# Three dense phases of a four-layer kernel: biases as three bf16 rows in one product, ternary weights and first input norms made one phase earlier

### What is the reference?

```python
# dense tail of the first layer (h: the Mamba output)
h = _ln(h + x, ln1_w, ln1_b)
f = jnp.einsum('bld,ed->ble', h, ffn_w1) + ffn_b1
f = jnp.where(f >= 0, f, SLOPE * f)
f = jnp.einsum('ble,de->bld', f, ffn_w2) + ffn_b2
return _ln(f + h, ln2_w, ln2_b)
...
# ternary layer
gamma = jnp.mean(jnp.abs(W))
Wq = jnp.clip(jnp.round(W / (gamma + EPS)), -1.0, 1.0)
...
h = jax.nn.relu(jnp.einsum('bsd,fd->bsf', x, Wq1) + b1)
out = jnp.einsum('bsf,df->bsd', h, Wq2) + b2
...
# projections of the attention
q = embedded @ Wq.T + bq
k = embedded @ Wk.T + bk
v = embedded @ Wv.T + bv
...
# how the layers are chained
x = x + _layernorm(_L0_attn_ref(_layernorm(x), ...))
x = x + _layernorm(_L0_ffn_ref(_layernorm(x), ...))
x = x + _layernorm(_L1_attn_ref(_layernorm(x), ...))
```

### What does the change do?

The bias arrives as three equal rows. At the start of each of the three phases GpSimd splits it into three bf16 parts, keeps one part in each row (by a product with a column of the identity), and TensorE adds it as one bf16 product of three rows with ones; TensorE waits for these rows before its first transposes. The sums of absolute values, their sum over partitions and the ternary weights of bit move into tail: ScalarE's part behind chunk 0, TensorE's and the bounds behind chunk 1, VectorE's behind chunks 4 and 5. The input norms of chunks 0 and 1 of bit and of project are made by the phase before (`FirstNorm`), on VectorE ahead of the norms of its last chunk; the phase itself starts with transposes of these, and its counters are advanced to match.

```diff
+class BiasRows:
+    OPS = 9
...
+    def make(self, pool, bias):
+        tt, (high, mid, low) = self.nc.gpsimd.tensor_tensor, self.part
+        own = Order(pool, self.own)
+        own.done(self.nc.gpsimd.memset(self.ones[:], 1.0))
+        own.done(self.nc.gpsimd.tensor_copy(high[:], bias[:]))
+        own.done(tt(self.rest[:], bias[:], high[:], ALU.subtract))
+        own.done(self.nc.gpsimd.tensor_copy(mid[:], self.rest[:]))
+        own.done(tt(low[:], self.rest[:], mid[:], ALU.subtract))
+        for k, part in enumerate(self.part):
+            own.done(tt(part[:], part[:], self.ident[0:SPLIT, k:k + 1].broadcast_to([SPLIT, DM]), ALU.mult))
+        own.done(tt(self.rows[:], high[:], mid[:], ALU.add))
+        tt(self.rows[:], self.rows[:], low[:], ALU.add).then_inc(self.ready, 1)
...
+    def add(self, out, stop=True):
+        return self.nc.tensor.matmul(out, self.ones[:], self.rows[:], start=False, stop=stop)
+class FirstNorm:
...
+    def begin(self, dve):
+        for c in range(2):
+            self.norms[c].begin(Order(dve, self.order[c]), lambda t: self.X[:, tok(c, t), :])
+    def power(self, pool, half):
+        for c in range(2):
+            self.norms[c].power(pool, half, 0)
+    def scale(self, dve):
+        for c in range(2):
+            self.norms[c].scale(dve, 0, lambda t: self.n[:, c, t, :], lambda t: self.X[:, tok(c, t), :]
+                                ).then_inc(self.done, 1)
...
@@ feed_forward, GpSimd
                 wait_past(pool, w_ready, N_LOADS)
+                bias.make(pool, b2)
...
+                def first_power(c, b):
+                    if isinstance(c, int) and c == NCH - 1:
+                        first.power(pool, half)
...
@@ feed_forward, ScalarE
-                if not tail:
-                    nc.scalar.activation(below[:], w1[:].rearrange("p k e -> p (k e)"), ACT.Abs,
-                                         accum_out=gamma[:, 0:1]).then_inc(abs_ready, 1)
...
+                def sizes(c, b):
+                    if isinstance(c, int) and c == 0:
+                        act.wait_ge(fetched, 16 * len(next_tiles))
+                        for q, w in enumerate(bit_w):
+                            wait_past(act, abs_ready, q)
+                            nc.scalar.activation(below[:], w[:].rearrange("p k e -> p (k e)"), ACT.Abs,
+                                                 accum_out=gamma[:, q:q + 1]).then_inc(abs_ready, 1)
...
@@ feed_forward, VectorE
+                def ternary_weights(c, b):
+                    if isinstance(c, int) and c == 1:
+                        dve.wait_ge(sum_ready, 1)
...
+                    elif isinstance(c, int) and c in (4, 5):
+                        q = c - 4
+                        flat = bit_w[q][:].rearrange("p k e -> p (k e)")
+                        setup.done(nc.vector.tensor_scalar(below[:], flat, bound[:, 1, q:q + 1], None, ALU.is_lt))
+                        setup.done(nc.vector.scalar_tensor_tensor(ternary[q][:].rearrange("p k e -> p (k e)"), flat,
+                                                                  bound[:, 0, q:q + 1], below[:], ALU.is_gt,
+                                                                  ALU.subtract))
+                def first_norm(c, b):
+                    if isinstance(c, int) and c == NCH - 1:
+                        dve.wait_ge(f_used, 3)
+                        first.begin(dve)
+                        first.scale(dve)
                 def in_begin(c, b):
-                    norm_in.begin(Order(dve, v_in, c * Norm.ORDERS), lambda t: X[:, tok(c, t), :])
+                    if tail or before(c, 2):
+                        norm_in.begin(Order(dve, v_in, c * Norm.ORDERS), lambda t: X[:, tok(c, t), :])
...
                     staged(dve, [(IN, in_begin), (OUT, out_begin), (IN, in_scale), (OUT, out_scale),
-                                 (DOWN, mid_begin), (UP, leak), (DOWN, mid_scale)])
+                                 (DOWN, first_norm), (DOWN, mid_begin), (UP, leak), (DOWN, mid_scale),
+                                 (OUT, ternary_weights)])
...
                     staged(dve, [(IN, in_begin), (OUT, out_begin), (UP, low_h), (IN, in_scale), (OUT, out_scale),
-                                 (UP, low_f)])
+                                 (DOWN, first_norm), (UP, low_f)])
...
@@ feed_forward, TensorE
-                pe.wait_ge(const_ready, 2)
-                if not tail:
-                    pe.wait_ge(abs_ready, 2)
-                    nc.tensor.matmul(bank[TB][:, 0:2], ones[:], gamma[:], start=True, stop=True).then_inc(sum_ready, 1)
-                    pe.wait_ge(q_ready, 1)
+                pe.wait_ge(bias.ready, 1)
+                def total_sizes(c, b):
+                    if isinstance(c, int) and c == 1:
+                        pe.wait_ge(const_ready, 2)
+                        pe.wait_ge(abs_ready, 2)
+                        nc.tensor.matmul(bank[TB][:, 0:2], ones[:], gamma[:], start=True, stop=True).then_inc(sum_ready, 1)
+                        pe.wait_ge(setup_own, 1)
...
-                        nc.tensor.matmul(out[:, 0:DM], ones[0:1, :], b2[:], start=False,
-                                         stop=True).then_inc(down_ready, 1)
+                        bias.add(out[:, 0:DM]).then_inc(down_ready, 1)
...
@@ project
+                bias.make(pool, v_b)
...
-                    norm.begin(own, lambda t: X[:, tok(c, t), :])
-                    if before(c, 2):
-                        dve.wait_ge(nT_ps, c - 1)
+                    if not before(c, 2):
+                        return
+                    norm.begin(own, lambda t: X[:, tok(c, t), :])
+                    dve.wait_ge(nT_ps, c - 1)
...
-                pe.wait_ge(const_ready, 2)
+                pe.wait_ge(bias.ready, 1)
...
-                        nc.tensor.matmul(out, ones[:], v_b[:], start=False, stop=True).then_inc(v_ps, 1)
+                        bias.add(out).then_inc(v_ps, 1)
```

More of the change, by code:

```diff
@@ L616, in ffn_shapes, with __init__, sb @@
 def ffn_shapes(hidden):
-    return [("w1", [P, KD, hidden]), ("w2", [P, hidden // P, DM]), ("b1", [P, hidden // P]), ("b2", [1, DM])]
+    return [("w1", [P, KD, hidden]), ("w2", [P, hidden // P, DM]), ("b1", [P, hidden // P]), ("b2", [SPLIT, DM])]
+class BiasRows:
+    OPS = 9
+    def __init__(self, nc, ctx, sem, name, ident):
+        def sb(part, dt):
+            return ctx.enter_context(nc.sbuf_tensor(f"{name}_bias_{part}", [SPLIT, DM], dt))
+        self.nc, self.ident = nc, ident
+        self.part = [sb(part, BF16) for part in ("high", "mid", "low")]
+        self.rest, self.rows = sb("rest", F32), sb("rows", BF16)
+        self.ones = ctx.enter_context(nc.sbuf_tensor(f"{name}_bias_ones", [SPLIT, P], BF16))
+        self.own, self.ready = sem(f"{name}_bias_own"), sem(f"{name}_bias_ready")
+    def make(self, pool, bias):
[10 more added lines that the diff above has]
+        tt(self.rows[:], self.rows[:], low[:], ALU.add).then_inc(self.ready, 1)
+        own.close(self.OPS)
+    def add(self, out, stop=True):
+        return self.nc.tensor.matmul(out, self.ones[:], self.rows[:], start=False, stop=stop)
@@ new lines, with __init__ @@
+class FirstNorm:
+    def __init__(self, nc, ctx, sem, name, eps, n, X):
+        self.norms = [Norm(nc, ctx, sem, f"{name}_first{c}", eps) for c in range(2)]
+        self.order = [sem(f"{name}_first_order{c}") for c in range(2)]
+        self.done, self.n, self.X = sem(f"{name}_first_done"), n, X
+    def begin(self, dve):
[8 more added lines that the diff above has]
+                                ).then_inc(self.done, 1)
@@ L623, in fetch, with feed_forward @@
         sp.dma_start(tile[:], a[src]).then_inc(fetched, 16)
-def feed_forward(nc, sem, X, ident, a, name, hidden, tail, own_tiles, next_tiles):
+def feed_forward(nc, sem, X, ident, a, name, hidden, tail, own_tiles, next_tiles, n, next_n, bit_hidden, ternary):
     NM = hidden // P
@@ L638, in feed_forward @@
         w1, w2, b1, b2 = (tile for tile, _ in own_tiles)
-        ones = sb("ones", [P, P])
         half = sb("half", [P, TPC])
-        n = sb("n", [P, 2, TPC, DM])
+        bias = BiasRows(nc, ctx, sem, name, ident)
         if tail:
@@ L645, in feed_forward @@
         else:
-            w1_t, w2_t = sb("w1_t", [P, KD, hidden], F32R), sb("w2_t", [P, NM, DM], F32R)
+            w1_t, w2_t = ternary
             hT_part = {x: sb(f"hT_{x}", [P, 2, KD, CH], F32R) for x in ("high", "low")}
@@ L653, in feed_forward @@
         norm_out = Norm(nc, ctx, sem, f"{name}_out", LN_EPS)
+        first = FirstNorm(nc, ctx, sem, name, LN_EPS, next_n, X)
         if tail:
@@ L658, in feed_forward @@
             x = sb("x", [P, 2, TPC, DM])
-        else:
+            ones = sb("ones", [P, P])
             gamma = sb("gamma", [P, 2])
             bound = sb("bound", [P, 2, 2])
-            below = sb("below", [P, KD * hidden])
+            below = sb("below", [P, KD * bit_hidden])
+            bit_w = [tile for tile, _ in next_tiles[:2]]
```

(96 more changed lines are left out.)

### What did one profiled run look like?

One profiled execution on the slowest core, in us unless ns is written; L12 is line 12 of the kernel. 1 busy time (PEld: TensorE's weight loads), 2 busy tenths in 40 slices (PEclk: granted clock), 3 DMA queues, 4 the chain that ended last, 5 costly groups with the idle time before them and its releaser, 6 DMA issues. The chain is left out here.

```text
span 5201.7 us, 85692 instructions
## 1 busy us (share of the span) xinstructions
PE 4534.0 (87%) x22194; PEld 2196.2 (42%) x22194; DVE 4337.5 (83%) x7543; ACT 3565.6 (69%) x7770; POOL 1501.7 (29%) x2055
## 2 busy tenths in 40 slices
PE   6888888768778999999899999998999998399998
PEld 2333333335564233333333333333333333388887
DVE  4999999966555999999999999999999997465654
ACT  4555555522443899899999999998989998344443
POOL 3666666633001011111111111111111111444432
PEclk8999999999788899999999999999999999699999
DMA  3444444420004011011101110111001100312121
GB/s 121 132 131 130 131 129 131 135 83 23 7 10 111 2 15 15 2 16 16 16 1 16 16 16 2 15 16 16 11 7 16 15 3 1 93 56 71 57 63 52
DMA packets 201609, 246.37 MB, mean 47 GB/s; under 512 B 82979, under 2 KB 112550, under 8 KB 197686
## 3 DMA queue, kind: packets, MB, share of 16 engines
q1 hardware_dynamic: 198118, 234.55, 17.8%
q10 hardware_dynamic: 3024, 6.34, 0.4%
HBM read 219.07 MB, written 21.76 MB: 46 GB/s over the span
## 5 line engine op out<-in xcount | busy, mean ns | idle before, releaser
L1445 DVE TENSOR_REDUCE a_neg_c<-a_S 128x1 f32<-128x512 f32 x4096 | 2486.8, 677 | 61.4 <-PE a_S L1491 57.5
L1429 ACT ACTIVATE a_prob<-a_B 128x512 f32<-128x512 f32 x2304 | 1347.4, 616 | 164.1 <-PE a_B L1504 156.0
L1491 PE MATMUL a_S<-a_k,a_q 96*128 96x512 bf16 x4096 | 1257.3, 390 | 213.1 <-ACT a_S L1416 159.5
L1416 ACT ACTIVATE a_S<-a_S,a_neg_c 128x512 f32<-128x512 f32 x1792 | 1214.8, 678 | 97.3 <-DVE a_neg_c L1445 91.0
L1504 PE MATMUL a_B<-a_q,a_k 99*128 99x512 bf16 x2304 | 840.1, 386 | 42.0 <-ACT a_prob L1429 18.0
L1491 PEld LDWEIGHTS a_S<-a_k,a_q 96*128 96x128 bf16 x4096 | 352.4, 99 | 997.2 <-ACT a_S L1416 689.4
L1378 POOL TENSOR_TENSOR a_kept<-a_prob,a_keep 128x128 f32<-128x128 f32 x512 | 231.0, 454 | 1871.5 <-ACT a_prob L1429 1867.4
L400 DVE TENSOR_TENSOR_SCAN m_h<-m_dA,m_h_end,m_dBx 128x512 f32<-128x512 f32 x512 | 625.0, 1261 | 33.8 <-PE m_Y L499 20.8
L253 POOL TENSOR_TENSOR m_h<-m_h,m_crep 128x1024 f32<-128x1024 f32 x256 | 602.5, 2353 | 37.8 <-POOL m_h_end L249 1.9
L499 PE MATMUL m_Y<-m_h,ident 128*128 128x512 f32 x1024 | 504.4, 627 | 100.1 <-POOL m_h L253 100.0
L340 ACT ACTIVATE m_dA<-m_dt,m_a_neg 128x512 f32<-128x512 f32 x512 | 334.7, 713 | 220.4 <-DVE m_h L400 217.1
(11 more groups left out here) (327 smaller groups left out, 6221.8 us busy)
## 6 DMA issues: line engine op xcount, KB each, us to landing
m_brep<-bc_states SPq DMA_DIRECT2D x256, 256.0 KB, 3.2
m_crep<-bc_states SPq DMA_DIRECT2D x256, 256.0 KB, 3.2
x_cw<-expert_weights SPq DMA_DIRECT2D x128, 256.0 KB, 3.2
parts<-p_parts SPq DMA_DIRECT2D x48, 256.0 KB, 2.5
a_q<-parts SPq DMA_DIRECT2D x96, 128.0 KB, 6.2
a_k<-parts SPq DMA_DIRECT2D x96, 128.0 KB, 6.9
X<-in_L_attn_x SPq DMA_DIRECT2D x4, 1024.0 KB, 10.9
tail_x<-in_x_tiles SPq DMA_DIRECT2D x8, 512.0 KB, 3.9
```

What stands on the lines that cost most here:

```text
L1416: nc.scalar.activation(ps, ps, ACT.Exp, bias=neg_c[:, b, i, c:c + 1], accum_out=sums_c[:, b, i, c:c + 1]).then_inc(low_summed, 1)
L1429: nc.scalar.activation(prob[:, x % RING], ring_bank("block", x)[:], ACT.Exp).then_inc(prob_ready, 1)
L1445: nc.vector.tensor_reduce(neg_c[:, b, i, c:c + 1], S[S_BANK[x]][:], AX.X, ALU.max, negate=True).then_inc(unit_max, 1)
L1491: nc.tensor.matmul(S[S_BANK[x]][:], q[0:QK_ROWS, b, i * P:(i + 1) * P], k[0:QK_ROWS, b, c * KC:(c + 1) * KC], start=True, stop=True).then_ ...
```

### How fast was the old version?

| | |
|---|---|
| time, median of 3 runs | 5207.12 us (5206.3 to 5209.12) |
| the profiled execution, its time / its span | 5203.4 us / 5201.7 us |
| mean granted TensorE clock, share of full speed | 0.957 |
| busy share of the span | TensorE 87%, VectorE 83%, ScalarE 69%, GpSimd 29% |
| tail: stretch of its products | about 1122 to 1292 us |
| TensorE busy in 1200 to 1290 us (last part of tail) | 9.4 to 10.0 us of each 10 us but one with 8.5 |
| bit: stretch of its products | about 1328 to 1526 us |
| project: stretch of its products | about 1540 to 1660 us |

### Faster or slower?

The edit saved 0.71% of the run time.

The kernel after takes 5169.59 us (median, 5167.88 to 5172.16), the kernel before on the same chip 5206.71 us (5204.57 to 5209.12): a ratio of 0.9929 with a 95% interval of 0.9912 to 0.9946, 37.1 us less. The profiled execution has a span of 5167.6 us against 5201.7 us.

The account below looks back on a forecast made before the run. TensorE was taken to bound the three phases. Terms -49 (products) + 3 (VectorE) - 12 (bit start) + 5 and 2 (tail, project starts) + 3 (sum wait) + 2 (moved work) = -46 us: 5161 us, between 5144 and 5178.

Parts of the forecast that it names:

- The products: Tail, bit and project: 32 bias adds a phase, 22.2, 23.8 and 22.4 us, become 6.4 us each; 49 us saved in all.
- the forecast's 3 us for VectorE: Project: VectorE, busy 8.7 of 10 us, has little room and may hold back 3 us of the saving.
- The start of bit: Start of bit to transposes: about 20 us with ternary weights becomes an 8 us wait for bias rows; 12 us saved.
- The starts of tail and project: Making rows takes 8 us ahead of tail's first root, about 5 us lost; replaces project's first norm, about 2 us lost.
- The sum over partitions in tail: Within tail: the sum makes TensorE wait once, about 3 us lost.
- ternary work and first norms "go to a VectorE with idle time, perhaps 2 us lost": Within tail: 7 us of ternary work and 8 us of first norms move onto VectorE; perhaps 2 us lost.
- The reason for slower that the prediction named: Small GpSimd operations cost 2.34 us, starts wait 24 us, only half of 49 us arrives: about 5230 us; slower, chance 0.03.

### Why the prediction came near

The main cause of the 37.1 us is the bias product. With the bf16 rows put into the kernel before and nothing moved, the time fell from 5204.37 to 5168.70 us and the three dense phases by 30.8 us. With the work moved and the float32 product kept, they fell by 9.4 us, 12.7 us in a second execution. Added one after the other, the rows gave 30.8 us of the phases, the ternary work moved into tail a further 5.0 us, and the early first norms 3 to 5 us. In the whole time only the rows show: with the ternary work moved as well, without the norms, the kernel took 5170.87 us beside the 5168.70 us. The forecast of 5161 us, a sum of -46 us, was in the right place, but in part by luck: the products were taken 9 us too large, the work on VectorE 11 us too small, and a gain of about 12 us in bit was not in the sum at all.

- **The products: right in mechanism, too large by 9 us.** The prediction took two float32 passes as 0.69 to 0.74 us of the path, from their busy time, and a bf16 product as 0.2 us: 49 us in three phases, of which VectorE would hold back 3 us. Counted from start to start, a bias product in tail held TensorE 0.63 us and now holds it 0.21 us; a token tile became 0.41 us shorter in tail, 0.42 us in bit (2.71 to 2.29 us, both with the work moved) and 0.41 us in project (1.68 to 1.27 us). That is 13 us a phase, 40 us in all. The estimate of 0.2 us held; the mis-sized part is the old product, whose busy time runs on under the next one. In project about 2 us came back at the end, where the last product is followed by 5.5 us in place of 3.3 us: VectorE works on there for 0.3 us, where before it ended 1.4 us ahead of that product. That is much as the forecast's 3 us for VectorE had it.
- **The start of bit: right.** The forecast put a wait for the rows in the place of the ternary weights, 8 us for 20 us: 12 us saved. Measured were 11.1 us (first transposes 17.4 us into the phase before, 6.3 us after). Both readings were too long, and the errors cancelled. The ten GpSimd operations of the rows took 0.20 to 0.66 us each.
- **The starts of tail and project: right.** Forecast 5 and 2 us lost to the making of the rows, measured 5.4 us up to tail's first down product and 1.6 us. Of the 5.4 us, 3.9 us lie before the first transposes; behind them the clock was half for longer (0.83 granted in 1131 to 1140 us, where before it was 1.00 in 1128 to 1136 us). That these waits are on the path was shown by making the rows behind the first roots: the three phases became a further 15.9 us shorter, and the time was 5144.66 us.
- **The sum over partitions in tail: right as a wait.** Forecast 3 us; TensorE waited 3.05 us. That chunk took 4.2 us longer, in part because the down product behind the wait ran at half clock: its first eight passes lasted 3.43 us, where they take 1.99 us at full clock.
- **The step that failed: ternary work and first norms "go to a VectorE with idle time, perhaps 2 us lost".** It cost about 11 us in tail, 9.2 us behind the last product and 2.2 us in the last chunk, and 1.2 us more at the end of bit. VectorE had idle time on average over tail (busy for 102.6 of 170 us before), but not at its end, where after the last product only the chain of VectorE and GpSimd counts. The two first norms stand in VectorE's order ahead of the norms of the last chunk, so all of their 6.6 us lengthen the end of tail; without them this end shrank from 25.9 to 19.3 us. It was 16.7 us before, and 18.0 us with the rows alone and nothing moved. The remaining 1.3 us and the 2.2 us of the last chunk came with the moved ternary work, whose last steps collide with GpSimd's products (4.28 us in place of 2.34 us) and make VectorE late: in the last chunk TensorE waited 2.05 us in place of 1.50 us for it and then ran at half clock. These parts depend on each other: with the float32 product kept and everything moved, the end of tail was 25.9 us too, and the last chunk no longer than the others.
- **Missing from the prediction: the clock in bit.** From its first transposes to its last product bit became 25.6 us shorter, of which the products are 13.4 us. The rest, 12 us, goes with the clock, but for about 1 us by which TensorE's waits for VectorE became shorter: the mean granted clock over that stretch rose from 0.89 to 0.95 of full speed. Before, the down products of six of the eight chunks began at 1.2 GHz, mostly after a wait of 3.0 us for VectorE; after, those of seven began at 2.4 GHz, mostly after a wait of 2.85 us. The length of the wait does not decide this: with the float32 product kept the wait is 2.85 us too, and the clock stays at 0.89 to 0.90. In the kernel after without the first norms, waits of 2.84 us were followed by 1.2 GHz in three chunks and by 2.4 GHz in two. The rows alone left the clock at 0.90, both parts together gave 0.95 and 0.97 in two executions, and the two variants of the whole change (without the first norms, or with the rows made later) 0.92. What decides it is open, and so is why the full gain came only with both parts; of the kernels with the rows, only the kernel after was profiled twice.

By phase: tail -13.2 (products) + 5.4 (start) + 4.2 (sum over partitions) + 2.2 (last chunk) + 9.2 (end) = +7.8 us, measured +7.7; bit -13.4 (products) - 12.2 (mostly clock) - 11.1 (start) + 1.2 (end) = -35.5 us; project -14.4 (products and what runs between them) + 1.6 (start) + 2.2 (end) = -10.6 us, measured -10.7. The reason for slower that the prediction named, small GpSimd operations at the price of large ones, did not come about.

### What carries over to other kernels?

Price a short product that stands in a stream by the distance of the starts around it, not by its busy time; here that was 0.42 us gained where busy time said 0.5 us. Work moved into an earlier phase is free only if it does not stand in that phase's last chain: look at what the engine does after the last product. Putting the extra work behind what others wait for is the next thing to try; no run here did. A small preparation that is needed late belongs behind the first work of the phase, and the wait for it at its first use: that was worth 15.9 us in the three phases here.

### What did the runs show of the hardware?

VectorE and GpSimd held each other up for whole operations. In the kernel after, GpSimd's 128x1024 product, 2.34 us alone, began 0.17 us into a VectorE comparison of 1.29 us and lasted 3.32 us. The VectorE operation with two SBUF inputs that came next lasted 4.32 us in place of 2.35 us, and GpSimd's sum behind it 4.28 us. A VectorE operation on 128x2 elements, begun 0.02 us behind such a GpSimd product, lasted 2.35 us, where the same operation took 0.17 us in the kernel before. The Trainium skill, page "SBUF — State Buffer", section "Who interferes with whom", says that the pair of SBUF ports which the two engines share is an exclusive lock for a whole instruction, and that a VectorE operation in a two-port mode or with two SBUF inputs takes part in it. The trace agrees: 3.32 us is 2.34 us and most of the 1.12 us that the comparison still had to run, and 4.32 us is 2.35 us and about 2 us of the GpSimd product that was under way. Whether the comparison, which has one SBUF input, ran in a two-port mode is not shown.

The granted clock over bit's products differed more between kernels than between executions of one kernel. It was 0.89 and 0.90 in two executions of the kernel with the float32 bias product and the moved work, and 0.95 and 0.97 in two of the kernel after, where the bias product is bf16 and TensorE starts 6 us later for the rows. With the rows made behind the first roots, so that TensorE started those 6 us sooner, it was 0.92 in the one execution profiled.
